# Shifted chunks by SyncE transfers, query norms as the scale of the exponential, key norms on GpSimd

**Profile.** How to read it: one execution, slowest core, us unless ns; L and a number is a source line. 1 busy time by engine, 2 the same in 40 slices (tenths; PEclk the granted TensorE clock), 3 DMA queues, 4 the chain that set the end, 5 groups by cost and what they waited for, 6 DMA issues and landing times. The chain is left out here.

```text
span 1035.6 us, 21351 instructions
## 1 busy us (share of the span) xinstructions
PE 904.3 (87%) x8423; PEld 688.2 (66%) x8423; DVE 695.2 (67%) x1080; ACT 625.4 (60%) x1360; POOL 503.7 (49%) x265
## 2 busy tenths in 40 slices
PE   3898998989679999999997998699999999979872
PEld 2555555646368888888775675588788888756551
DVE  2644535353479988898872454898888988724775
ACT  0233333333168788887874774687888887767550
POOL 0500001050266667766750554766767666505663
PEclk9799999999879999999998998899999999999995
DMA  7200000000011111111110000111111111100001
GB/s 251 58 2 21 1 1 21 1 1 1 0 32 33 33 33 38 37 33 33 33 43 1 1 1 0 32 33 33 33 33 39 37 33 33 34 10 1 22 21 41
DMA packets 26349, 29.56 MB, mean 29 GB/s; under 512 B 5986, under 2 KB 17164, under 8 KB 25996
## 3 DMA queue, kind: packets, MB, share of 16 engines
q1 hardware_dynamic: 24076, 25.32, 9.9%
q10 hardware_dynamic: 2176, 2.88, 0.8%
HBM read 9.05 MB, written 2.10 MB: 11 GB/s over the span
## 5 line engine op out<-in xcount | busy, mean ns | idle before, releaser
L928 POOL TENSOR_TENSOR qkr<-rc,rs 128x1024 f32<-128x1024 f32 x64 | 152.0, 2376 | 123.9 <-DVE qkn L1053 113.1
L930 POOL TENSOR_TENSOR rn<-ss,mhalf 128x16 f32<-128x16 f32 x64 | 186.3, 2911 | 41.3 <-DVE ss L1073 40.8
L966 ACT ACTIVATE prb<-ps,nmx 128x128 f32<-128x128 f32 x512 | 138.8, 391 | 0.0
L958 ACT ACTIVATE pT<-ps 128x512 f32<-128x512 f32 x128 | 77.6, 606 | 69.5 <-PE ps L1102 69.5
L1093 PE MATMUL ps<-wqkv_main,hT_rest 128*128 128x512 f32 x192 | 91.2, 475 | 14.7 <-ACT sq L998 10.0
L1039 DVE TENSOR_TENSOR rc<-ps,tcos 128x1024 f32<-128x1024 f32 x64 | 78.4, 1224 | 36.8 <-PE ps L1095 36.7
L1028 DVE TENSOR_REDUCE nmx<-ps 128x4 f32<-128x512 f32 x128 | 82.5, 686 | 24.9 <-PE ps L1126 24.9
L1102 PE MATMUL ps<-ident,prb 128*128 128x128 f32 x512 | 84.1, 288 | 14.8 <-ACT oT L980 13.9
L1053 DVE TENSOR_TENSOR qkn<-qkr,rn 128x1024 f32<-128x1024 f32 x64 | 85.7, 1340 | 5.8 <-POOL rn L930 5.6
L347 ACT ACTIVATE prob<-ps,nmax 128x128 f32<-128x128 f32 (+7 forms) x32 | 23.7, 741 | 98.0 <-DVE nmax L434 98.0
L296 POOL TENSOR_TENSOR yrs<-yvar,mhalf 128x4 f32<-128x4 f32 x8 | 8.1, 1007 | 153.8 <-DVE yvar L426 153.8
(11 more groups left out here) (166 smaller groups left out, 2152.7 us busy)
## 6 DMA issues: line engine op xcount, KB each, us to landing
VA<-VB SPq DMA_DIRECT2D x128, 130.0 KB, 2.3
out<-VB SPq DMA_DIRECT2D x8, 256.0 KB, 2.3
rel<-in_c_rel ACTq DMA_DIRECT2D x1, 1536.0 KB, 8.0
wqkv<-in_L_ffn_wqkv SPq DMA_DIRECT2D x2, 768.0 KB, 4.2
xin<-in_L_attn_x SPq DMA_DIRECT2D x3, 512.0 KB, 4.0
rot<-in_c_rot SPq DMA_DIRECT2D x1, 1024.0 KB
w<-in_L_ffn_w SPq DMA_DIRECT2D x2, 341.0 KB
xin<-in_L_attn_x ACTq DMA_DIRECT2D x1, 512.0 KB, 4.6
```

The lines of the kernel that those rows point to most:

```text
L928: nc.gpsimd.tensor_tensor(qkr[:], rc[:], rs[:], ALU.add).then_inc(add_r, 1)
L930: nc.gpsimd.tensor_tensor(rn16[:, j % 2, :], ss16[:, j % 2, :], mhalf[:], ALU.pow).then_inc(rn_r, 1)
L966: last = nc.scalar.activation(prb[:, j % 2, k, :], ps[:, BS + f, h * P:(h + 1) * P], ACT.Exp, bias=nmx[:, k:k + 1])
```

**Timings so far.**

| | before |
|---|---|
| median of 3 runs | 1034.78 us (1034.17 to 1034.8) |
| the profiled execution: time, span | 1037.4 us, 1035.6 us |
| mean granted TensorE clock | 0.954 |
| PE, matmuls | 904.3 us (87%) |
| PEld, weight loads | 688.2 us (66%) |
| DVE (VectorE) | 695.2 us (67%) |
| ACT (ScalarE) | 625.4 us (60%) |
| POOL (GpSimd) | 503.7 us (49%) |
| 720 to 860 us: PE, DVE, ACT, POOL busy | 135.83, 125.32, 115.44, 96.55 us of 140 |
| GpSimd's add (L928), power (L930), mean of one | 2376 ns, 2911 ns |
| GpSimd's subtraction at a chunk (L913), mean of one | 1274 ns |
| VectorE's scaling of queries and keys (L1053), from 772.26 us | 1.22 us |
| VectorE's maxima (L1028) behind it: idle before them, for the scores | 0.18 us |
| VectorE's smallest operations (L1073, L1079), mean of one | 0.18 us, 0.20 us |
| transposes of on (L1150): first weight load, first matmul | 769.51 us, 769.72 us |

**Task.**

```python
# x: (4, 1024, 128). Eight heads of 64, windows of 64 tokens, two layers.
x = layernorm(x + relative_attention(x))        # first stage, one head, causal
y = x
for l in range(2):
    h = shift_token(y)                          # second half of the features comes from the token before
    q, k, v = split(h @ wqkv[l])
    q, k = q / |q| * q_scale, k / |k| * k_scale # norms per token and head
    q, k = rotary_xpos(q, k)
    # each window of 64 queries sees its own 64 keys and the 64 before, causally
    attn = softmax(8 * q @ k.T, masked)
    y = y + (attn @ v) @ wo[l]
    h = layernorm(shift_token(y)) * ln_g + ln_b
    a, g = split(h @ w1[l] + b1[l])
    y = y + (a * gelu(g)) @ w2[l] + b2[l]
out = layernorm(x + y)
```

**Modification.** Five things change in the windowed attention:

- The shifted chunk is brought into hT by two SyncE transfers from XS instead of two ScalarE copies. hT has two buffers, and a chunk's transfers are issued one or more chunks ahead.
- The queries are transposed as they come from the rotation, not normalized. The query norm is a scale of the exponential (one per token and head), and its bias is the maximum times that scale, one new VectorE operation (shift) on 128x8 elements.
- The keys alone are multiplied with their norms, by GpSimd (kn). VectorE's multiplication of queries and keys is gone.
- The masked value is -1e24 instead of -1e30.
- The buffers wqkv and rot of the preparation lie in the part of XS that the layers fill later. qkr holds three query buffers and one of keys, and rn16 four tiles.

```diff
+OUTSIDE = -1e24
...
-    masks = np.stack([np.where(a, 0.0, MASKED) for a in (m0, m)], 0).reshape(2, 2, W, P)
+    masks = np.stack([np.where(a, 0.0, OUTSIDE) for a in (m0, m)], 0).reshape(2, 2, W, P)
...
+        hT = sb("hT", [P, 2, CH])
...
-        wqkv = sb("wqkv", [P, 3 * INNER], stack=sa)
+        staging = XS[:, B:2 * B, :].rearrange("p b t -> p (b t)")
+        wqkv = staging[:, 0:3 * INNER]
+        rot = staging[:, 3 * INNER:3 * INNER + NT * 4 * DH].rearrange("p (t a d) -> p t a d", a=4, d=DH)
...
-                nc.gpsimd.memset(XS[:, :, 0:1], 0.0).then_inc(s_init, 1)
+                nc.gpsimd.memset(XS[:, 0:B, 0:1], 0.0).then_inc(s_init, 1)
...
+                pool.wait_ge(q_split, 6)
+                nc.gpsimd.memset(XS[:, B:2 * B, 0:1], 0.0).then_inc(s_init, 1)
+                pool.wait_ge(s_init, 4)
...
-        hT = sb("hT", [P, CH], stack=turn)
         hT_main = sb("hT_main", [P, 2, CH], F32R, turn)
         hT_rest = sb("hT_rest", [P, 2, CH], F32R, turn)
         sq = sb("sq", [P, 2, CH], stack=turn)
         ss16 = sb("ss16", [P, 2, 16], stack=turn)
-        rn16 = sb("rn16", [P, 2, 16], stack=turn)
+        rn16 = sb("rn16", [P, 4, 16], stack=turn)
         rc = sb("rc", [P, 2, CH], stack=turn)
         rs = sb("rs", [P, 2, CH], stack=turn)
-        qkr = sb("qkr", [P, 2, CH], stack=turn)
-        qkn = sb("qkn", [P, 2, 2, CH], stack=turn)
+        qkr = sb("qkr", [P, 4, CH], stack=turn)
+        kn = sb("kn", [P, 2, CH], stack=turn)
         prb = sb("prb", [P, 2, H, P], stack=turn)
         nmx = sb("nmx", [P, H], stack=turn)
+        shift = sb("shift", [P, H], stack=turn)
...
@@ -892,25 +900,48 @@
 
             return b * (NC * per) + (FIRST + (l * B * NC + t // TC) * per + k)
 
+        def tile(b, t):
+
+            return n0 + b * NT + t
+
         def copied(b, t):
 
             return b * (4 * NT) + (FIRST + 16 * ((n0 + t) // 4 + 1))
 
         @block.sync
         def _(sp):
+            def shifted(c):
+
+                g, b, o = l * B * NC + c, l * B + c // NC, c % NC * CH
+                sp.wait_ge(x_r, FIRST + g + 1)
+                if g >= 2:
+                    sp.wait_ge(h_r, FIRST + g - 1)
+                sp.dma_start(hT[0:D // 2, g % 2, :], XS[0:D // 2, b, 1 + o:1 + o + CH]).then_inc(hs_r[g % 2], 16)
+                sp.dma_start(hT[D // 2:D, g % 2, :], XS[D // 2:D, b, o:o + CH]).then_inc(hs_r[g % 2], 16)
+
+            shifted(0)
+            shifted(1)
             for b in range(0, B):
                 for t in range(NT):
+                    if t % TC == 1 and b * NC + t // TC + 2 < B * NC:
+                        shifted(b * NC + t // TC + 2)
                     sp.wait_ge(v_r, cnt(b, t, 1, 1))
                     sp.dma_start(VA[0:W, t % 4], VB[0:W, t % 4]).then_inc(va_own[t % 4], 16)
                     sp.dma_start(VA[W:P, (t + 1) % 4], VB[W:P, t % 4]).then_inc(va_bef[t % 4], 16)
 
+        def scaled_keys(eng, b, j):
+
+            eng.tensor_tensor(kn[:, j % 2, :].rearrange("p (h d) -> p h d", h=H),
+                              qkr[:, 3, :].rearrange("p (h d) -> p h d", h=H),
+                              rn16[:, j % 4, H:2 * H].unsqueeze(2).to_broadcast([P, H, DH]), ALU.mult).then_inc(kn_r, 1)
+
         @block.gpsimd
         def _(pool):
             def split(b, t):
 
                 c = t // TC % NC
                 pool.wait_ge(hm_r, chunk(b, t, 1, 1))
-                nc.gpsimd.tensor_tensor(hT_rest[:, c, :], hT[:], hT_main[:, c, :].bitcast(F32),
+                nc.gpsimd.tensor_tensor(hT_rest[:, c, :], hT[:, c, :], hT_main[:, c, :].bitcast(F32),
                                         ALU.subtract).then_inc(h_r, 1)
 
             def step(b, t, end):
@@ -924,34 +955,33 @@
                     pool.wait_ge(rc_r, cnt(b, j, 1, 1))
                     pool.wait_ge(rs_r, cnt(b, j, 2, 2))
                     if due(cnt(b, j)):
-                        pool.wait_ge(qkn_r, cnt(b, j))
-                    nc.gpsimd.tensor_tensor(qkr[:], rc[:], rs[:], ALU.add).then_inc(add_r, 1)
+                        pool.wait_ge(kn_r, cnt(b, j))
+                    if due(cnt(b, j - 2)):
+                        pool.wait_ge(tq_mm, cnt(b, j - 2))
+                    q = tile(b, j) % 3
+                    nc.gpsimd.tensor_tensor(qkr[:, q:4:3 - q, :], rc[:], rs[:], ALU.add).then_inc(add_r, 1)
                     pool.wait_ge(ssr, cnt(b, j, 1, 1))
-                    nc.gpsimd.tensor_tensor(rn16[:, j % 2, :], ss16[:, j % 2, :], mhalf[:], ALU.pow).then_inc(rn_r, 1)
+                    if due(cnt(b, j - 3)):
+                        pool.wait_ge(e_r, cnt(b, j - 3, 2))
+                    nc.gpsimd.tensor_tensor(rn16[:, j % 4, :], ss16[:, j % 2, :], mhalf[:], ALU.pow).then_inc(rn_r, 1)
+                    pool.wait_ge(add_r, cnt(b, j, 1, 1))
+                    pool.wait_ge(rn_r, cnt(b, j, 1, 1))
+                    if due(cnt(b, j - 1)):
+                        pool.wait_ge(tk_mm, cnt(b, j - 1))
+                    scaled_keys(nc.gpsimd, b, j)
 
             loops(pool, "pool", step)
 
         @block.scalar
         def _(act):
-            def shift(b, t):
-
-                db, tt = tiles(t)
-                c = tt // TC
-                g = b * NC + (FIRST + l * B * NC + db * NC + c)
-                act.wait_ge(x_r, g + 1)
+            def shifted_main(b, t):
+
+                g = tile(b, t) // TC
+                act.wait_ge(hs_r[g % 2], FIRST + 32 * (g // 2 + 1))
                 if due(cnt(b, t - TC)):
                     act.wait_ge(qk_mm, cnt(b, t - TC))
                     act.wait_ge(v_mm, cnt(b, t - TC))
-                if due(chunk(b, t)):
-                    act.wait_ge(h_r, chunk(b, t))
-                src = b + (l * B + db)
-                lo, up = (0, D // 2), (D // 2, D)
-                nc.scalar.activation(hT[lo[0]:lo[1]].unsqueeze(1),
-                                     XS[lo[0]:lo[1], bass.ds(src, 1), 1 + c * CH:1 + (c + 1) * CH], ACT.Copy).then_inc(hs_r, 1)
-                nc.scalar.activation(hT[up[0]:up[1]].unsqueeze(1),
-                                     XS[up[0]:up[1], bass.ds(src, 1), c * CH:(c + 1) * CH], ACT.Copy).then_inc(hs_r, 1)
-                act.wait_ge(hs_r, chunk(b, t, 2, 2))
-                nc.scalar.activation(hT_main[:, c, :], hT[:], ACT.Copy).then_inc(hm_r, 1)
+                nc.scalar.activation(hT_main[:, g % 2, :], hT[:, g % 2, :], ACT.Copy).then_inc(hm_r, 1)
 
             def keep_pT(b, j, f):
                 act.wait_ge(pt_mm, cnt(b, j, 2, f + 1))
@@ -959,22 +989,22 @@
                                      ACT.Copy).then_inc(pt_r, 1)
 
             def exps(b, j):
+                act.wait_ge(sh_r, cnt(b, j, 1, 1))
                 for f in range(2):
-                    act.wait_ge(mx_r, cnt(b, j, 2, f + 1))
                     for h in range(4):
-                        k = 4 * f + h
+                        k, head = 4 * f + h, 2 * h + f
                         last = nc.scalar.activation(prb[:, j % 2, k, :], ps[:, BS + f, h * P:(h + 1) * P], ACT.Exp,
-                                                    bias=nmx[:, k:k + 1])
+                                                    bias=shift[:, k:k + 1], scale=rn16[:, j % 4, head:head + 1])
                     last.then_inc(e_r, 1)
 
             def step(b, t, end):
                 if t == -4:
-                    shift(b, 0)
+                    shifted_main(b, 0)
                 if t == -3:
                     act.wait_ge(ini, 5)
                 j = t + 5
                 if j % TC == 0 and j < end:
-                    shift(b, j)
+                    shifted_main(b, j)
                 if t >= 0:
                     act.wait_ge(ot_mm, cnt(b, t, 1, 1))
                     nc.scalar.activation(oT[:], ps[:, BP, :].rearrange("p (m n) -> p m n", n=P), ACT.Copy).then_inc(ot_r, 1)
@@ -1027,6 +1057,10 @@
                 for f in range(2):
                     nc.vector.tensor_reduce(nmx[:, 4 * f:4 * f + 4], ps[:, BS + f, :].rearrange("p (h n) -> p h n", n=P),
                                             AX.X, ALU.max, negate=True).then_inc(mx_r, 1)
+                dve.wait_ge(mx_r, cnt(b, j, 2, 2))
+                dve.wait_ge(rn_r, cnt(b, j, 1, 1))
+                nc.vector.tensor_tensor(shift[:].rearrange("p (f h) -> p f h", f=2), nmx[:].rearrange("p (f h) -> p f h", f=2),
+                                        rn16[:, j % 4, 0:H].rearrange("p (h f) -> p f h", f=2), ALU.mult).then_inc(sh_r, 1)
 
             def step(b, t, end):
                 j = t + 4
@@ -1046,14 +1080,6 @@
                             ro[:, :, :, o0:o0 + HH], qk[:, :, :, i0:i0 + HH],
                             tsin[:, l, tt, :, i0:i0 + HH].unsqueeze(2).to_broadcast([P, 2, H, HH]),
                             ALU.mult).then_inc(rs_r, 1)
-                j = t + 3
-                if 0 <= j < end:
-                    dve.wait_ge(add_r, cnt(b, j, 1, 1))
-                    dve.wait_ge(rn_r, cnt(b, j, 1, 1))
```

(40 more changed lines are left out.)

**Outcome.** Run time went up by 1.6%.

| | before | changed |
|---|---|---|
| median | 1034.79 us (1034.17 to 1036.55, 4 runs) | 1052.07 us (1050.19 to 1055.84, 4 runs) |
| profiled execution: time, span | 1037.4, 1035.6 us | 1050.19, 1048.4 us |
| PE, DVE, ACT, POOL busy | 904.3, 695.2, 625.4, 503.7 us | 912.2, 651.4, 649.2, 568.5 us |

The changed kernel is slower: ratio 1.0158, 95% interval 1.0127 to 1.0189. The forecast was 1024 us and faster.

The account below looks back on a forecast made before the run. TensorE was taken to bound the windowed attention. Chunk changes -17, layer starts -2, the new VectorE operation +6, a second wait in the transposes +2 gave -11 us: 1024 us, range 1013 to 1035 us.

Parts of the forecast that it names:

- TensorE sets the pace, and less work on VectorE is worth nothing by itself: Windowed attention: TensorE busy 135.83 of 140 us; dropping VectorE's 1.22 us scaling gains nothing, since the maxima already wait for scores.
- The chunk change returns 17 us, and some 2 us at the starts of the layers: Chunk-change tiles (9.08 against 7.86 us): early transfers end TensorE's wait for oT, about 1.2 us x 14, plus layer starts.
- The new VectorE operation takes 0.17 to 0.20 us, and 0.1 us a tile of it reaches TensorE, 6 us in all: Maxima times query norm, before the sum of squares, delays on, which has 0.06 us to spare: 64 x 0.1 = 6 us.
- GpSimd's load fits: Windowed attention: with the key scaling, GpSimd goes from 5.3 to about 6.6 us a tile, which still fits.
- The other side, 1042 us: Key scaling much over 1.3 us holds rotation buffers beyond 7.86 us; on's delay reaches TensorE whole, 13 us; slower 0.11.

**Why the prediction was wrong.**

The main cause of the measured 1052.07 us (before: 1034.79 us) is that GpSimd's add of the rotation blocks the one small VectorE operation that the change puts between the scores and the attention output, and that this path had only 0.06 us of slack. The product of maxima and query norms takes 0.17 us when GpSimd is idle, 0.40 us in an ordinary tile and 0.95 us after a chunk change; in 60 of 64 tiles it ends 0.02 to 0.03 us after the add. With the add held back until this operation was done, it took 0.17 us on the same operands; but the add then lay over the clamp of the sums of squares (1.43 instead of 0.17 us) and the kernel took 1100.34 us. Behind the blocked operation, nearly level, stands a second limit: with a scale operand the eight exponentials of a tile take 2.91 instead of 2.17 us, and ScalarE comes late to the copy of oT, the transposed attention output. An ordinary tile takes 8.13 us where the new operation is blocked, with the scale or without it, 8.01 us where it is free and the scale stays, and 7.91 us with neither limit; before the change it took 7.85 us.

- **TensorE sets the pace, and less work on VectorE is worth nothing by itself: right.** VectorE's busy time fell by 44 us and the kernel became slower. With the chunk part alone (SyncE transfers and two hT buffers, norms as before) the ordinary tile stayed at 7.85 us.
- **The chunk change returns 17 us, and some 2 us at the starts of the layers: right in mechanism, near in size.** With the chunk part alone the kernel took 1018.23 us, 16 us less than 1034.15 us in the runs beside it; the tile with the chunk change fell from 9.08 to 7.95 us.
- **The new VectorE operation takes 0.17 to 0.20 us, and 0.1 us a tile of it reaches TensorE, 6 us in all: this step failed.** The duration was taken from two operations of this size: a clamp (0.18 us), which as a rule runs while GpSimd does nothing, and a reciprocal (0.20 us), whose operand lies in PSUM. The new one reads two SBUF operands and stands right behind the maxima of the scores, where GpSimd's add was already running before the change, until 0.88 us after the maxima in ordinary tiles and 0.31 us after them in the tile after a chunk change. The change moved that end to 0.41 us and to 0.95 us behind the maxima, so the new operation lies under the add in both. In ordinary tiles the new operation takes 0.23 us more, after a chunk change 0.78 us more, and the tile 8.13 and 8.68 instead of 7.85 us. Where nothing blocked it and the exponentials had no scale, a tile took 7.91 us: 0.06 us more than before, about 4 us over the kernel. So the term as forecast was sound for an operation that runs free, and the mistake is that it doesn't.
- **The exponentials were taken as unchanged: this failed too.** They appear in no term of the forecast. An exponential takes 469 instead of 391 ns with its scale read from SBUF; started as before, the eight of a tile end 0.74 us later. With the new operation free (GpSimd's key scaling removed), leaving the scale out took the kernel from 1038.52 to 1024.61 us; with it blocked this gave 2 us, inside the spread. The Trainium skill (page "ScalarE: Activation LUTs", section "What ACT_TABLE_LOAD costs") gives about 93 ns for each per-partition operand of an activation; the tiles here agree, 0.74 us over eight.
- **GpSimd's load fits: right in amount, wrong as a measure.** The key scaling takes 1.04 us, under the 1.3 us forecast, and GpSimd still idles. It is when GpSimd runs that costs: with its key scaling removed, which lets the add end before the product begins, the kernel took 1038.52 us, 13.5 us less. That edit also removes GpSimd work and one wait of TensorE, so its 13.5 us isn't the blocking alone by construction; but no wait of TensorE for the scaled keys stands in the changed kernel's trace.
- **The other side, 1042 us, was named with the wrong mechanism:** key scaling much over 1.3 us holding the rotation's buffers. Nor does the price named for it add up: 13 us for on's delay in place of 6 us takes the sum to 1031 us, and the other 11 us had no term. The price set on the delay of on, the scaled attention output (0.2 us a tile in full), was too low as well: the ordinary tile grew by 0.28 us.

The sum as measured: -16 us for the chunk part, +34 us for the norms (the scale operand, the new operation, and the keys' scaling on GpSimd). Of the 34 us, 27.5 us (1052.07 - 1024.61) go with the key scaling on GpSimd and the scale operand removed together; the last 6 us are between that kernel and the chunk part alone (1018.23 us), 4 of them the 0.06 us a tile, and some 2 us the difference of the chip runs (the kernel before took 1036.53 and 1034.15 us beside them). The profiled executions say the same: in the two stretches of attention together the norms cost 30.2 us (519.7 against 489.5), 27.2 us of which go with the two removed.

The trace of the kernel before had the warning in it. This is an ordinary tile; the maxima end at 775.15 us, where the new operation was to stand, and the add at 776.03 us:

```profile
773.65 2.38 POOL L928 TENSOR_TENSOR qkr<-rc,rs 128x1024 f32<-128x1024 f32 x1 [2.04 <-DVE qkn L1053]
```

```profile
773.86 1.29 DVE L1028 TENSOR_REDUCE nmx<-ps 128x4 f32<-128x512 f32 x2 [0.18 <-PE ps L1126]
775.06 1.21 DVE L1070 TENSOR_REDUCE ss<-sq 128x16 f32<-128x1024 f32 x1
```

And two VectorE operations stretch beside GpSimd's (minimum, median, maximum in ns):

```profile
L1073 DVE TENSOR_SCALAR ss<-ss x64: 174/175/1400, 281.1 to 897.8; 128x16 f32<-128x16 f32 x64
L1053 DVE TENSOR_TENSOR qkn<-qkr,rn x64: 1215/1216/1878, 285.2 to 901.1; 128x1024 f32<-128x1024 f32 x64
```

The clamp took 1.40 us once, at the start of the second layer, and ended at 653.89 us, 0.03 us after the add (653.86):

```profile
651.50 2.36 POOL L928 TENSOR_TENSOR qkr<-rc,rs 128x1024 f32<-128x1024 f32 x1 [1.50 <-DVE qkn L1053]
```

```profile
652.49 1.40 DVE L1073 TENSOR_SCALAR ss<-ss 128x16 f32<-128x16 f32 x1
```

VectorE's scaling of queries and keys, also with both inputs in SBUF, took 1.22 to 1.23 us in the 50 tiles without a GpSimd operation beside it and up to 1.88 us in the 14 where GpSimd's subtraction lay over it; in one of these the subtraction ran until 796.61 us:

```profile
795.34 1.27 POOL L913 TENSOR_TENSOR hT_rest<-hT,hT_main 128x512 fp32r<-128x512 f32 x1 [0.16 <-ACT hT_main L954]
```

```profile
795.83 1.87 DVE L1053 TENSOR_TENSOR qkn<-qkr,rn 128x1024 f32<-128x1024 f32 x1
```

The stretch between the layers was 1.4 us longer and the one behind the second layer 3.5 us longer in the profiled execution. The first goes with the granted clock and not with the change. In the eight profiled executions it took 109.8 to 110.7 us in the four with 20.5 us at a granted clock of 0.5 (1.2 GHz) (among them the kernel before, and the changed kernel without the scale operand), 112.2 to 112.4 us in the three with 27.3 us (among them the changed kernel), and 112.8 us in the one with 30.3 us. The second had 29.5 instead of 22.6 us at 1.2 GHz, and in the six other executions, with 24.5 to 33.2 us of it, took 128.2 to 131.4 us, the kernel with the chunk part alone included (129.1 us); that all of its 3.5 us come from the clock isn't shown.

Not settled: whether an add moved a little, so that it clears both the product and the clamp, would bring the changed kernel under 1034 us. With GpSimd's key scaling removed the add clears both in nearly every tile, and the kernel still took 1038.52 us, so with the scale operand kept it looks unlikely.

**What to carry to other kernels.**

Before a small VectorE operation with its inputs in SBUF goes onto a path without slack, look in the timeline for GpSimd's operations at the very place where it will stand, first as they lie now and then at the times that the change will give them: here it lasted until GpSimd's add ended, though it had 8 elements per partition. Take the price of such an operation from one with operands in the same memory and the same neighbour on GpSimd. Moving work off an engine also moves the start of what follows, and so who blocks whom. When an edit returns nothing, look for a second limit of the same height before calling the term free, and test the two removed together.

**What was not expected of the hardware.**

- A 128x8 product of two SBUF operands took 0.17 us alone and up to 1.64 us beside GpSimd's 2.38 us add, and a 128x16 clamp of one SBUF operand, written back to SBUF, 0.17 us alone and 1.43 us beside the add. The profile books the blocked time as busy time of VectorE, so it appears in no list of waits: the sign is the common end, within 0.04 us for these two.
- Operations that had an input in PSUM weren't held by the add: without the key scaling the sum with the residual (one 128x128 operand in PSUM, one in SBUF) took its 0.29 us inside the add and without one alike, and the maxima of a tile took 1.29 us inside it. Nor was the sum of squares, with its one SBUF input (1.21 us). The output's scaling took its 0.69 us inside GpSimd's power, but that says little on the power, since in the windowed attention no VectorE operation with two full inputs in SBUF started inside it.
- A scale operand from SBUF added 78 ns to the mean of a 128x128 exponential (391 to 469 ns), and 0.74 us to eight in a row.
